# Narrower waits on reused PSUM banks in a graph-attention kernel on eight cores

## The chip, the cores and the metric

The kernel runs on all 8 NeuronCores of one Trainium2 chip. Each core works on 2 of the 16 graphs and no core exchanges data with another. The metric is the device time in microseconds of the slowest core. The engines are called by the names of the profile: PE (matrix multiplies and transposes), PEld (its weight loads), DVE (vector), ACT (scalar), POOL (GpSimd) and SP (which issues DMAs).

## What is computed

Two residual layers on x (16 graphs, 512 nodes, 384 features), with adj a sparse 512 x 512 matrix per graph:

```python
h = relu(layernorm(x))
q, k, v = heads(h @ Wq + bq), heads(h @ Wk + bk), heads(h @ Wv + bv)   # 12 heads of 32
s = q @ k.T / sqrt(32) + beta * adj
s = where(adj > 0, s, -9e15)
x = x + softmax(s) @ v

h = relu(layernorm(x))
for wl, bl, ws, bs, wr, br, g, be in layers:                            # 2 layers
    a = softmax(h @ h.T / sqrt(384)) * adj
    a = a / (a.sum(-1) + 1e-10)
    ctx = upper(a) @ (h @ wl.T + bl) + diag(a) * (h @ ws.T + bs) + lower(a) @ (h @ wr.T + br)
    h = relu(layernorm(ctx) * g + be)
x = x + h
```

## The kernel before

Each core has graphs b = 0 and b = 1. The work is cut into pieces, named kind.b.k, and each engine runs its own pieces in an order that is written out by hand (`PE_ORDER`, `ACT_ORDER`, `DVE_ORDER`, `POOL_ORDER`, `SP_ORDER`). The engines meet only through semaphores. The kinds that matter here:

- qk: a projection of 128 rows of q or k, 9 matmuls of 512 columns (L513). ACT makes the high fp16 half from the bank (L733), DVE the low half (L900).
- sc: scores of 4 heads for one block of 128 nodes, 12 matmuls (L631). They always go to banks 0, 1, 4 and 5 (`SCORE_BANKS`), one head to each. The next sc waits until all masks before it are done.
- ms: DVE adds the mask to one head's scores while it copies them out of the bank, and finds the row's largest (L792, with `neg_max`). It counts up `masked`. There are 48 to a graph, 96 in all, and they run in order.
- xp: ACT's exponential of one unit (L656).
- tu: PE turns (transposes) one unit of probabilities into a side bank (L519), and one engine copies it out to `pt`: ACT (L674) or, for the units listed in `VECTOR_TAKES`, DVE (L867). `pt_ready` is a pair of semaphores, one counted up by ACT and one by DVE.
- pv: probabilities times v for 4 heads (L576, or L564 for those steps whose probabilities were turned by DMA instead). ACT copies the result (L740). ot: PE turns that back (L582), DVE scales it (L919, L925), POOL adds it to x (L1093).
- u, wt, pr, cx: the second layer's score matrix, turned weights, projections (L513), and context (cx: 15 matmuls, L616), which DVE reads (L998) before the layer norm (L823 to L848).

Eight PSUM banks hold all of PE's results. Banks 2, 3, 6 and 7 are side banks from the start; the four score banks become side banks after the last sc (sc.1.11). `PE_BANKS` names the bank of each piece, and `place_banks` notes with it what the bank held before. `take_bank` (L494 to L507) is where PE waits until that is out of it.

There are 268 pieces on PE. In 72 of them the bank held a turned tile; in four (cx.0.5, pv.1.9, tu.1.46, ot.1.9) it is a score bank, taken for the first time as a side bank. `takes(b, k, v)` is the number of tiles that ACT (v = 0) or DVE (v = 1) has copied when tile k and all tiles before it in number are out. So for a bank that held tile k, the kernel before waits for the engine that copied k, and also for the other engine's copies of all tiles with a lower number.

These stretches of the orders are of use below:

```
PE    tu.0.15-16 ot.0.1 sc.0.5
PE    sc.0.10 ot.0.6 tu.0.37 qk.1.3 tu.0.38 sc.0.11 tu.0.39 pv.0.8-9 ot.0.7-8
DVE   ms.0.40-43 ot.0.6 tu.0.35 qk.1.3 tu.0.39 ms.0.44-45
PE    sc.1.11 cx.0.4-5 pv.1.8-9 ot.1.8 tu.1.44-46
DVE   ms.1.40-44 pr.0.23 ms.1.45 ot.1.6-7 cx.0.4 la.0.12 ms.1.46-47 cx.0.5
```

qk.1.3 goes to bank 3, which held tu.0.36 (copied by ACT). tu.0.35 is one of DVE's. tu.0.16 also goes to bank 3, which held tu.0.14 (copied by ACT); tu.0.13 is one of DVE's. cx.0.5 goes to bank 0, whose last scores are read by ms.1.44.

Of the kernel before, what the change touches and what calls it, by code (L numbers as in the profile page):

```python
# [26 lines left out]
B, N, D = GRAPHS // CORES, 512, 384  # L27
# [4 lines left out]
G = P // HD  # L32
UNITS = H * T
# [44 lines left out]
def is_crossed(kind, b, k):  # L78

    return (b, k // G) in CROSSED["steps"] if kind == "tu" else (b, k) in CROSSED.get(kind, ())  # L80
# [6 lines left out]
SCORE_BANKS, SIDE_BANKS = (0, 1, 4, 5), (2, 3, 6, 7)  # L87
# [137 lines left out]
def pieces_to(per, b, k):  # L225

    return [(bb, kk) for bb in range(b + 1) for kk in range(per if bb < b else k + 1)]
# [10 lines left out]
def turned_to(kind, b, k):  # L238

    return sum(not is_crossed(kind, *w) for w in pieces_to(PER[kind], b, k))  # L240
# [7 lines left out]
def taken_by_vector(i, n):  # L248
    return n in VECTOR_TAKES[i]


def takes(i, n, vector):

    return sum(taken_by_vector(a, m) == vector and not is_crossed("tu", a, m) for a, m in pieces_to(UNITS, i, n))
# [9 lines left out]
    return any((b, k) in CROSSED["steps"] for k in range(STEPS))  # L264


def bank_due(before):

    if before == "scores":
        return [("masked", B * UNITS)]  # L270
    kind, b, k = before
    if kind == "tu":
        return [(f"pt_ready_{name}", takes(b, k, v)) for v, name in enumerate(("act", "dve")) if takes(b, k, v)]
    return [(f"emptied_{kind}", turned_to(kind, b, k))]


def build(nc, x, adj, weights, rows, cols, beta, heads, out):
    ctx = ExitStack()
    with ctx:
# [3 lines left out]
        def sem(name):  # L283
            return ctx.enter_context(nc.semaphore(name))
# [72 lines left out]
        masked = sem("masked")  # L357
        exped = sem("exped")
        pt_ready = [sem("pt_ready_act"), sem("pt_ready_dve")]
# [117 lines left out]
        def wait_taken(eng, i, n):  # L477

            for vector in range(2):
                if takes(i, n, vector):  # L480
                    eng.wait_ge(pt_ready[vector], takes(i, n, vector))
# [15 lines left out]
        def _(pe):  # L497
            def take_bank(kind, b, k):

                bank, before = BANKS[kind, b, k]  # L500
                if before == "scores":
                    pe.wait_ge(masked, B * UNITS)
                elif before and before[0] == "tu":
                    wait_taken(pe, before[1], before[2])
                elif before:
                    pe.wait_ge(emptied[before[0]], turned_to(*before))
                return ps[:, bank, :]  # L507
# [14 lines left out]
            def piece(kind, b, k):  # L522
# [4 lines left out]
                elif (kind, b, k) == ("qk", 0, 0):  # L527
                    warm(WARM_FOLD)
                dst = take_bank(kind, b, k)
                if kind in ("h1", "xt"):  # L530

# [706 lines left out]
```

## Time and profile before

| | |
|---|---|
| time, median of 3 runs | 295.8 us (295.06 to 297.35) |
| time of the profiled execution | 295.58 us |
| span of its slowest core (core 4) | 293.8 us |
| spans of the eight cores | 288.6 to 293.8 us |
| busy on core 4: PE, DVE, ACT, POOL | 91%, 84%, 62%, 59% |
| PE matmuls, DVE instructions | 2611, 675 |

The time of an execution is the span of the slowest core and 1.7 us around it (295.58 - 293.84). A busy share says how full an engine is, not what holds the end; for that the waits and the timeline are read. An idle row in the profile gives, in brackets, how long the engine had nothing to do before the instruction, and what released it. "issue" there means that no engine's instruction could be named for it.

### The profile page before, as it was taken

The page shows a single profiled execution, that of the slowest core. Times are in us where ns is not written, and L with a number is a line of the kernel's source. Part 1 is how long each engine was busy: PE and PEld are TensorE (multiplying, and loading weights), DVE is VectorE, ACT ScalarE, POOL GpSimd, SP SyncE. Part 2 cuts the span into 40 slices and gives each one's busy share as a digit, 9 for nine tenths or more (in the row PEclk, how much of TensorE's full clock was granted, in tenths as well). Part 3 has the DMA queues.
Part 4 walks back from the last instruction along what each step waited for, and adds up shares of the span by engine and source line. Part 5 has one row for each costly group of instructions (what it writes and reads, how often), then busy time and mean ns, then how long its engine had stood idle before and what let it go on. Part 6 is the DMA issues. An engine that isn't in the chain of part 4 may idle for free.

```text
span 293.8 us, 7390 instructions; the slowest of 8 cores (288.6 to 293.8 us)
## 1 busy us (share of the span) xinstructions
PE 268.6 (91%) x2611; PEld 169.0 (58%) x2611; DVE 246.0 (84%) x675; ACT 181.0 (62%) x432; POOL 174.4 (59%) x218
## 2 busy tenths in 40 slices
PE   5889999999599999999899999969999969999880
PEld 1644677767267565666466675626665635665540
DVE  3769899998648998997999999865987999879786
ACT  1437999999649978696558699991413730135300
POOL 4799817818706999457824829883864223233663
PEclk9999999999779999999999999988999999999996
DMA  6997002224020383238830709661600052002342
GB/s 163 330 310 250 7 2 80 84 83 120 0 74 0 81 219 63 39 65 137 102 58 2 143 16 134 93 125 38 181 1 2 0 107 39 0 0 39 71 143 107
DMA packets 51716, 25.77 MB, mean 88 GB/s; under 512 B 43104, under 2 KB 49504, under 8 KB 51552
## 3 DMA queue, kind: packets, MB, share of 16 engines
q1 hardware_dynamic: 50528, 23.86, 35.7%
q10 hardware_dynamic: 1152, 1.45, 1.8%
q8 instruction: 21, 0.34, 0.5%
q14 instruction: 15, 0.12, 0.2%
HBM read 13.24 MB, written 1.57 MB: 50 GB/s over the span
## 4 chain that ended last, share of the span: by engine, by line
PE 69%; DVE 11%; issue 5%; ACT 5%; DMA 4%; POOL 3%; SPq 1%; ACTq 0%; DVEq 0%
PE ps L513 27%; PE ps L519 13%; PE ps L616 9%; PE ps L589 6%; PE ps L576 6%; PE ps L631 5%; DMA x_res<-in_x 4%; ACT sp L656 2%; POOL w L1072 2%; DVE ln_st L823 2%; ACT pt L674 1%; PE ps L564 1%; PE ps L582 1%; DVE xn L998 1%; DVE sp L792 1%
## 5 line engine op out<-in xcount | busy, mean ns | idle before, releaser
L513 PE MATMUL ps<-w,ht 128*128 128x384 f16 x432 | 73.8, 326 | 0.2
L656 ACT ACTIVATE sp<-sp,neg_max 128x512 f32<-128x512 f32 x96 | 68.6, 720 | 6.0 <-DVE neg_max L792 5.9
L792 DVE CUSTOM_DVE_ANT_0 sp<-ps,maskb 128x512 f32<-128x512 f32 x96 | 62.0, 685 | 4.0 <-PE ps L631 3.5
L513 PEld LDWEIGHTS ps<-w,ht 128*128 128x128 f16 x432 | 42.0, 98 | 26.5 <-issue 0.7
L1072 POOL TENSOR_TENSOR w<-hf,w 128x384 f16<-128x384 f32 x32 | 30.3, 957 | 39.2 <-ACT w L749 39.2
L519 PE MATMUL ps<-ident,sp 128*128 128x128 f32 x288 | 39.0, 278 | 0.3 <-issue 0.3
L519 PEld LDWEIGHTS ps<-ident,sp 128*128 128x128 f32 x288 | 32.6, 142 | 7.8 <-issue 3.8
L674 ACT ACTIVATE pt<-ps 128x512 f32<-128x512 f32 x58 | 32.0, 594 | 7.4 <-PE ps L519 7.4
L1076 POOL TENSOR_TENSOR nat<-sp,nat 128x512 f16<-128x512 f32 x24 | 28.2, 1187 | 5.9 <-ACT nat L665 5.9
L616 PE MATMUL ps<-w,wt 128*128 128x384 f16 x144 | 27.2, 332 | 3.0 <-DVE neg_max L792 2.9
L513 PE MATMUL ps<-h_t,w 128*128 128x512 f16 (+1 forms) x135 | 26.7, 353 | 3.2 <-issue 3.1
L749 ACT ACTIVATE w<-hf 128x384 f16<-128x384 f32 x32 | 16.2, 521 | 14.4 <-DVE hf L974 14.4
L1023 POOL TENSOR_SCALAR ln_ve<-ln_mv 128x1 f32<-128x1 f32 x32 | 7.9, 247 | 24.9 <-DVE ln_mv L825 23.5
L1026 POOL TENSOR_TENSOR ln_rs<-ln_ve,minus_half 128x1 f32<-128x1 f32 x32 | 20.7, 645 | 2.7
L616 PE MATMUL ps<-w,wd 128*128 128x384 f16 x96 | 19.2, 338 | 3.2 <-issue 2.3
L1093 POOL TENSOR_TENSOR x_res<-x_res,o_n 128x128 f32<-128x128 f32 x24 | 11.4, 482 | 17.7 <-DVE o_n L925 17.5
L616 PEld LDWEIGHTS ps<-w,wt 128*128 128x128 f16 x144 | 14.0, 99 | 13.4 <-DVE neg_max L792 3.3
L589 PE MATMUL ps<-ht 128*128 128x512 f16 (+3 forms) x144 | 21.5, 299 | 0.0
L513 PEld LDWEIGHTS ps<-h_t,w 128*128 128x128 f16 x135 | 11.8, 100 | 14.9 <-issue 5.8
L724 ACT ACTIVATE ht<-ps 128x384 f16<-128x384 f32 x16 | 7.5, 489 | 19.5 <-PE ps L519 19.5
L656 ACT ACTIVATION_READ_ACCUMULATOR sp<-sp,neg_max 128x1 f32 x96 | 18.9, 197 | 0.0
L576 PE MATMUL ps<-pt,v_nat 128*32 128x128 f32 x576 | 18.7, 275 | 0.0
(100 smaller groups left out, 502.6 us busy)
## 6 DMA issues: line engine op xcount, KB each, us to landing
u_sb<-in_weights SPq DMA_DIRECT2D x4, 576.0 KB, 6.3
adj_mix<-in_adj SPq DMA_DIRECT2D x2, 1024.0 KB, 6.8
row_t<-in_rows SPq DMA_DIRECT2D x1, 1920.0 KB, 14.0
adj_mix<-in_weights SPq DMA_DIRECT2D x3, 576.0 KB, 3.9
out<-x_res SPq DMA_DIRECT2D x8, 192.0 KB, 2.0
maskb<-in_adj SPq DMA_DIRECT2D x4, 256.0 KB, 10.5
maskb<-in_adj ACTq DMA_DIRECT2D x4, 256.0 KB, 2.9
pt<-in_weights SPq DMA_DIRECT2D x2, 384.0 KB, 10.6
```

The source lines that it names most:

```text
L513: last = nc.tensor.matmul(dst, left(c, a), right(c, b), start=(n == 0), stop=(n == len(terms) - 1))
L519: last = nc.tensor.transpose(dst[:, nodes(j)], src(j), ident[:, :])
L576: last = nc.tensor.matmul(dst[HD * g:HD * g + HD, 0:P], v_nat[:, c, P * m + HD * g:P * m + HD * g + HD], pt[:, (UNITS * b + G * k + g) % P ...
L589: last = nc.tensor.matmul(dst[:, P * t:N], ht[:, a, c, nodes(t)], ht[:, bb, c, P * t:N], start=(c == 0 and a == bb), stop=(c == C - 1 and ...
L616: last = nc.tensor.matmul(dst[:, 0:D], lhs, h16[:, side, bb, c, :], start=(n == 0), stop=(n == 3 * len(terms) - 1))
L656: nc.scalar.activation(sp[:, r, :], sp[:, r, :], ACT.Exp, bias=neg_max[:, n:n + 1], scale=-1.0, accum_out=z_att[:, n:n + 1]).then_inc(expe ...
L674: nc.scalar.activation(pt[:, (UNITS * b + k) % PT_RING, :], bank_of(kind, b, k), ACT.Copy).then_inc(pt_ready[0], 1)
L749: nc.scalar.activation(h16[:, mat, 0, t, :], hf[:, mat, :], ACT.Copy).then_inc(pr_hi, 1)
L792: nc.vector.tensor_tensor_reduce(sp[:, r, :], ps[:, SCORE_BANKS[n % G], :], maskb[:, t, :], -SCORE_SCALE, BIG, ALU.add, ALU.min, neg_max[: ...
L1026: nc.gpsimd.tensor_tensor(ln_rs[:, norm, t:t + 1], ve, minus_half[:, :], ALU.pow).then_inc(ln_inv[norm], 1)
L1072: nc.gpsimd.tensor_tensor(h16[:, mat, 1, t, :], hf[:, mat, :], h16[:, mat, 0, t, :], ALU.subtract).then_inc(pr_lo, 1)
L1076: nc.gpsimd.tensor_tensor(natural(kind, b, k)[:, N:], sp[:, (UNITS * b + k) % SP_RING, :], natural(kind, b, k)[:, 0:N], ALU.subtract).then ...
```

## The change

A bank that held a turned tile is waited for on one semaphore: that of the engine which copied that tile out. A score bank that is taken as a side bank is waited for up to the last mask that reads this bank (count 93 for bank 0, 94 for bank 1, 95 for bank 4, 96 for bank 5) where it was count 96 for all four. The function `bank_due`, which nothing calls, is taken out. Orders, banks and all computing stay as they are.

```diff
                 bank, before = BANKS[kind, b, k]
                 if before == "scores":
-                    pe.wait_ge(masked, B * UNITS)
+                    pe.wait_ge(masked, B * UNITS - G + SCORE_BANKS.index(bank) + 1)
                 elif before and before[0] == "tu":
-                    wait_taken(pe, before[1], before[2])
+                    vector = taken_by_vector(before[1], before[2])
+                    pe.wait_ge(pt_ready[vector], takes(before[1], before[2], vector))
                 elif before:
                     pe.wait_ge(emptied[before[0]], turned_to(*before))
                 return ps[:, bank, :]
```

`wait_taken`, as it was called here, waits on each of the two semaphores whose count is above zero (L481).

## Rows read from the trace of the kernel before

**Rows 1.** Cores: span, mean granted PE clock
```profile
core 1: 288.6 us, clock 0.992
core 4: 293.8 us, clock 0.974
core 5: 290.7 us, clock 0.993
```

**Rows 2.** Page, part 4: share of the span on the chain that ended last, by engine
```profile
PE 69%; DVE 11%; issue 5%; ACT 5%; DMA 4%; POOL 3%; SPq 1%; ACTq 0%; DVEq 0%
```

**Rows 3.** Waits of PE, core 4: waiter <- releaser: us in total, times, longest
```profile
PE ps L513 <- issue: 3.1, 1, 3.1
PE ps L616 <- DVE neg_max L792: 2.9, 1, 2.9
PE ps L616 <- issue: 2.3, 1, 2.3
```

**Rows 4.** Timeline, core 4: start, length, engine, line, operation [idle before <- releaser]
```profile
73.01 1.58 ACT L674 ACTIVATE pt<-ps 128x512 f32<-128x512 f32 x3
...
77.72 0.68 DVE L867 COPY pt<-ps 128x512 f32<-128x512 f32 x1
...
78.50 4.00 PE L513 MATMUL ps<-h_t,w 128*128 128x512 f16 x9 [3.09 <-issue]
...
87.07 0.44 PE L582 MATMUL ps<-ident,o_t 128*128 128x128 f32 x2
```

**Rows 5.** Timeline of the same stretch on core 1, all engines
```profile
76.09 0.72 ACT L656 ACTIVATE sp<-sp,neg_max 128x512 f32<-128x512 f32 x1
...
76.73 0.68 DVE L867 COPY pt<-ps 128x512 f32<-128x512 f32 x1
...
77.51 2.10 PE L513 MATMUL ps<-h_t,w 128*128 128x512 f16 x9 [3.09 <-issue]
...
79.71 0.69 ACT L733 ACTIVATE qk_next<-ps,col 128x512 f16<-128x512 f32 x1 [2.81 <-PE ps L513]
...
80.44 0.75 DVE L900 SCALAR_TENSOR_TENSOR qk_next<-ps,col,qk_next 128x512 f16<-128x512 f32 x1 [3.02 <-ACT qk_next L733]
...
83.39 0.44 PE L582 MATMUL ps<-ident,o_t 128*128 128x128 f32 x2
```

**Rows 6.** Windows, core 4: busy of each engine, granted PE clock, DMA
```profile
70.00:89.00 19.00, 15.91 (x208) 10.34 (x207) 12.31 (x35) 11.89 (x32) 9.53 (x10) 0.82 0.21 60
190.00:206.00 16.00, 13.10 (x151) 7.78 (x150) 9.76 (x31) 8.97 (x23) 10.44 (x15) 0.89 0.46 78
```

**Rows 7.** Timeline, core 4, from the last scores' masks to the next pv
```profile
191.48 0.69 DVE L792 CUSTOM_DVE_ANT_0 sp<-ps,maskb 128x512 f32<-128x512 f32 x1 [1.44 <-PE ps L631]
...
196.77 1.14 PE L616 MATMUL ps<-w,wt 128*128 128x384 f16 x3 [2.88 <-DVE neg_max L792]
...
200.94 0.85 PE L564 MATMUL ps<-pt,v 128*32 128x128 f16 x48
```

**Rows 8.** Timeline of the same stretch on core 1
```profile
193.15 0.66 PE L616 MATMUL ps<-w,wt 128*128 128x384 f16 x3 [2.88 <-DVE neg_max L792]
193.42 0.71 ACT L656 ACTIVATE sp<-sp,neg_max 128x512 f32<-128x512 f32 x1
...
195.69 0.85 PE L564 MATMUL ps<-pt,v 128*32 128x128 f16 x48
195.91 0.61 DVE L998 SCALAR_TENSOR_TENSOR xn<-hs,u_dia,ps 128x384 f32<-128x384 f32 x1 [2.82 <-PE ps L616]
...
196.59 0.28 ACT L740 ACTIVATE o_t<-ps 128x128 f32<-128x128 f32 x1 [2.37 <-PE ps L564]
```

**Rows 9.** Timeline, core 4, around tu.0.16
```profile
45.39 1.28 DVE L867 COPY pt<-ps 128x512 f32<-128x512 f32 x2
...
46.17 0.63 PE L519 MATMUL ps<-ident,sp 128*128 128x128 f32 x4 [0.28 <-issue]
```

**Rows 10.** Source L467, core 4: PE's semaphore instructions there, ns, first and last
```profile
L467 PEldq EVENT_SEMAPHORE  x39: 51/51/51, 16.3 to 270.2; - x39
```

More of the change, by code:

```diff
@@ L264, in split_graph @@
     return any((b, k) in CROSSED["steps"] for k in range(STEPS))
[L267 to L274, printed above, removed]
 def build(nc, x, adj, weights, rows, cols, beta, heads, out):
```

## The prediction

> **What bounds the kernel now.** I read the spans of the cores first, then the chain that ended last, then PE's waits, and last the timeline around each wait that the change touches.
>
> The spans run from 288.6 us on core 1 to 293.8 us on core 4 [rows 1]. The program is the same on each, so the reader should ask at once what core 4 has and core 1 has not. The mean granted clock says it: 0.974 against 0.992. Core 5 has a full clock too (0.993) and still needs 290.7 us; it is late from the start on, by its loads. So there are two kinds of loss, and the slowest core has the first kind.
>
> The chain goes through PE for 69% of the span and through DVE for 11%; "issue", time with no named releaser, is 5% [rows 2]. PE's own long waits after the start are three: 3.1 us before a projection (L513, "issue"), 2.9 us before a context product (L616, released by DVE's mask, L792), 2.3 us before another L616 ("issue") [rows 3]. The change can only help where a wait that it narrows is the one that came last. I went through all 76 pieces (72 turned banks, 4 score banks) and asked of each whether the count that is dropped was reached later than the count that is kept and later than PE's end of the piece before. That is so at three places.
>
> **Place 1, qk.1.3.** On core 4 PE stands idle for 3.09 us and starts at 78.50 [rows 4]. Its bank held tu.0.36, whose copy is the third of ACT's that end at 73.01 + 1.58 = 74.6 us, before PE went idle at 75.4. What ended the wait is DVE's copy L867 (tu.0.35), from 77.72 to 78.40: it has nothing to do with bank 3, but its number is lower. The profile names no releaser since the wait sits in a semaphore instruction ahead of the matmul; the ends of the copies give it away.
>
> With the narrow wait qk.1.3 starts 3.09 us earlier. What is late next? I use core 1, where the clock is full [rows 5]. PE would start at 74.42 and be done 2.10 later at 76.5. ACT is in exponentials until 76.09 + 0.72 = 76.8; then it takes the high half at 76.8 where it was 79.71, so it moves by 2.9 of PE's 3.09 (its idle time there, 2.81, is the bound from below). DVE ends the copy of tu.0.35 at 77.4 and takes the low half at once, at 77.5 where it was 80.44: 2.9 (idle there 3.02). Behind qk.1.3 PE has tu.0.38, sc.0.11, tu.0.39 and pv.0.8. sc.0.11 waits for ms.0.43, which stands on DVE ahead of tu.0.35, so it is done by 76.7. pv.0.8 does need tu.0.35, but that is there at 77.4, and PE gets to it only three pieces after qk.1.3. So nothing takes the place of the wait, and the PE start of ot.0.7 (83.39) moves by the whole 3.09. I take 3.1; bounds 2.8 and 3.1.
>
> On core 4 there is more. qk.1.3 takes 4.00 us there and 2.10 on core 1 [rows 4, 5]: in the window from 70 to 89 us the granted clock is 0.82 [rows 6], so for part of it PE ran at 1.2 GHz and not at 2.4, after the idle 3.09 us. From the start of qk.1.3 to ot.0.7 core 4 takes 87.07 - 78.50 = 8.57 us and core 1 83.39 - 77.51 = 5.88: 2.7 us that go with the stall.
>
> **Place 2, cx.0.5.** PE is idle for 2.88 us, then starts as DVE's mask ends [rows 7]. It waits for mask 96, as it goes to a score bank. Bank 0 was last read by ms.1.44, at 191.48 + 0.69 = 192.2, before PE went idle at 193.9. So the narrow wait is met. The other inputs of cx.0.5 are those of cx.0.4, which ran just before, and its own turned weights, three pieces of the second layer earlier.
>
> Next after it, on core 1 [rows 8]: PE gets to pv.1.8 at 195.69 - 2.88 = 192.8. DVE was idle for 2.82 us before it reads cx.0.5 (L998), but it still has ms.1.46 and ms.1.47 to do first, which end as PE's wait ended; so it moves by at most 2.82. ACT was idle for 2.37 us before it copies pv.1.8 (L740): it has the last exponential until 194.1, so it moves by 2.4 only. ot.1.8 needs that copy, but PE has pv.1.9 in between, which covers most of the difference. I take 2.7; bounds 2.4 and 2.9. pv.1.9, tu.1.46 and ot.1.9 come behind it on PE, when mask 96 is done in either kernel, and gain nothing of their own.
>
> On core 4 the clock is 0.89 in the window [rows 6], and cx.0.5 to pv.1.8 takes 200.94 - 196.77 = 4.17 where core 1 takes 195.69 - 193.15 = 2.54: 1.6 us more that go.
>
> **Place 3, tu.0.16.** PE is idle for 0.28 us and starts at 46.17; the first of DVE's two copies (tu.0.13) ends at 45.39 + 0.64 = 46.0 [rows 9]. Its own bank's copy, by ACT, is far ahead. I take 0.2; bounds 0 (the loads of weights in that stage may hold what follows) and 0.28.
>
> **The other 69 pieces** lose a wait that was met already, or none. For 68 of the 72 turned banks there is one wait less. A semaphore instruction of PE takes 51 ns [rows 10], so the bound is 68 x 0.051 = 3.5 us if each wait had its own and each lay on the path. I take 0: PE's sequencer runs ahead and does them while the matmuls of the piece before go on.
>
> The Trainium skill (Perfetto Trace Analysis, Identifying Dependency Chains) says that an instruction which waits on several engines may have EventSemaphore instructions put in front of it. Read as a price on every dropped wait it would make the time 3.5 us shorter, 283.0; the trace has such instructions at 51 ns each, and the sum is better made without them.
>
> **Moved or added**: nothing. No piece, copy or DMA changes its place on a queue, and no wait is new. ACT and DVE were idle at place 1 [rows 5], POOL is the engine that is least full, and all DMAs issued later hang on the same pieces, so I expect the gain of a place to be carried to the end.
>
> **Sum.** Each core saves 3.1 + 2.7 + 0.2 = 6.0 us. Core 4 also gets back 2.7 + 1.6 and comes to 293.8 - 10.3 = 283.5. Core 1 comes to 282.6. Core 5 had no clock to get back: 290.7 - 6.0 = 284.7, and it is now the slowest. The longest span falls by 293.8 - 284.7 = 9.1, and the time of the profiled execution, 295.58, to 286.5 us. The median of the runs before is 0.2 above that execution, which I leave out.
>
> **Rivals.**
> 1. *The forecast*, 286.5 us; its own range is 284.0 to 287.8 (at the low end the bounds in favour, 3.1 + 2.9 + 0.3, and no core later than core 1: 288.6 - 6.3 = 282.3, with the 1.7 around it 284.0; at the high end 2.8 + 2.4 + 0 on core 5, 287.2, and 0.6 for a core that starts still later). Chance 0.76.
> 2. *The clock still falls on the slowest core*, at another stall: the 2.3 us one is left [rows 3]. For: with full clock elsewhere the slowest core is the one with bad luck. Against: that stall cost no core its clock here. It costs what one fall costs, 1.6 to 2.7: 288.1 to 289.2 us. Chance 0.11.
> 3. *DVE takes place 1 back*: PE runs ahead, and then waits as long for DVE, which at 84% of the span is the next fullest and is busy until 77.4 in any case. Then the stall and its clock fall stay, and core 4 keeps only place 2 and 3: 293.8 - 2.7 - 1.6 - 0.2 = 289.3, time 291.1. Against it: the idle 3.02 and 2.81 us of DVE and ACT. Chance 0.07.
> 4. *It does nothing*, because a wait that is kept ends where the dropped one ended: 295.6 us. Against: the ends of the kept copies, above. Chance 0.04.
> 5. *Slower*: PE's work, now denser on all cores, is granted less clock in the stretch after 206 us, where PE sets the end. Core 4 lost 2.7 us in a window of 19 us at a mean of 0.82, that is 3.4 us of clock; to lose the 9.1 us that are won, the slowest core must lack about 9.1 x 3.4 / 2.7 = 11.5 us of clock there, a mean of 0.85 over the last 80 us. With twice that, the time is 304.7 us. Rows against it: falls stand only behind idle time in [rows 4, 6, 7]. Chance 0.02. The Trainium skill (TensorE: Matmul & The Clock Gate, Part 1) has a rule that speaks for it: cores of a die in dense matmuls together are held to 13/16 of the clock. By it the 91% of the span in which PE is busy would take 16/13 as long, about 62 us more. The trace does not bear it out: the eight means are 0.974 to 0.993.
>
> **How the numbers follow.** Time 286.5 us. The range is 284.0 to 289.8: the forecast's own and the whole of rival 2. About 1% is what a measurement here can tell from no change, so faster means under 292.8: cases 1 to 3, 0.94; within 1%: case 4, 0.04; slower: 0.02.
>
> **What would show it.** In the profile after, the wait of 3.1 before L513 and that of 2.9 before L616 from the mask are gone; qk.1.3 (L513 x9, 512 columns) takes 2.1 us on every core; the clock of all cores is near 0.99; from the DVE copy L867 to the next pv PE is idle for no more than 0.5 us at a time; core 5, or whichever starts latest, is the slowest at about 285. The spread of the spans shrinks from 5.2 us to about 2. Wrong would be: a new PE wait of 2 us or more between 74 and 90 us (rival 3), or a clock of 0.98 and less on the slowest core (rival 2).

## The result and the profile after

The changed kernel takes 287.69 us (median of 4 runs, 287.18 to 288.36) where the kernel before, beside it, takes 296.27 (4 runs, 295.06 to 297.35). The ratio is 0.9713, with a 95% interval of 0.9667 to 0.9758. The profiled execution took 287.58 us. The forecast was 286.5 with a range of 284.0 to 289.8. Now and then all four cores of one die run at a lower clock and the execution takes longer (304.9 us once for the kernel before, 329.6 us once for after_ms, with 0.82 to 0.85 on that die); the ratios leave such executions out.

The page of the profiled execution, slowest core (core 6): busy times, granted clock by slices, and shares of the chain that ended last (compare [rows 2]).

```profile
span 285.8 us, 7380 instructions; the slowest of 8 cores (282.2 to 285.8 us)
...
PE 266.3 (93%) x2611; PEld 168.6 (59%) x2611; DVE 245.2 (86%) x675; ACT 181.1 (63%) x432; POOL 173.9 (61%) x218
...
PEclk9999999999999999999999999999999979999996
...
PE 66%; DVE 13%; ACT 5%; issue 5%; DMA 4%; POOL 4%; SPq 2%; DVEq 0%; ACTq 0%
```

The work is the same (2611 matmuls, 675 DVE instructions); the span is 8.0 us shorter. One slice of the clock is still low, at 229 to 236 us, where the change did nothing. (The last slice reads 6 in the kernel before too; PE has hardly any work in it.) The cores, answering to [rows 1]:

```profile
core 0: 283.3 us, clock 0.993
core 1: 284.0 us, clock 0.987
core 2: 282.2 us, clock 0.992
core 3: 284.3 us, clock 0.987
core 4: 282.3 us, clock 0.991
core 5: 285.4 us, clock 0.987
core 6: 285.8 us, clock 0.986
core 7: 282.4 us, clock 0.991
```

The clocks fall into two groups, 0.991 to 0.993 and 0.986 to 0.987. So half of the cores still lose some clock, and the two slowest are among them. PE's waits on core 6, answering to [rows 3] (these lines stand nine lower in the changed kernel: L504 is L513 of before, L607 is L616, L622 is L631, L783 is L792):

```profile
PE ps L607 <- issue: 2.3, 1, 2.3
PE ps L622 <- DVE neg_max L783: 1.3, 1, 1.3
```

The 3.1 us one and the 2.9 us one are gone. What is left after the start is the 2.3 us one before cx.1.0, and 1.3 us before sc.1.6. Now place 1 on core 0, answering to [rows 4, 5]:

```profile
72.64 1.58 ACT L665 ACTIVATE pt<-ps 128x512 f32<-128x512 f32 x3
...
74.44 0.60 PE L510 MATMUL ps<-ident,sp 128*128 128x128 f32 x4
...
74.88 2.11 PE L504 MATMUL ps<-h_t,w 128*128 128x512 f16 x9
...
76.83 0.60 PE L510 MATMUL ps<-ident,sp 128*128 128x128 f32 x4
...
77.35 0.68 DVE L858 COPY pt<-ps 128x512 f32<-128x512 f32 x1
77.42 0.68 ACT L724 ACTIVATE qk_next<-ps,col 128x512 f16<-128x512 f32 x1
...
78.70 2.14 PE L567 MATMUL ps<-pt,v_nat 128*32 128x128 f32 x64
...
80.77 0.44 PE L573 MATMUL ps<-ident,o_t 128*128 128x128 f32 x2
```

tu.0.37 (74.44), qk.1.3 (74.88) and tu.0.38 (76.83) follow one another with no idle time, all of them ahead of DVE's copy of tu.0.35 (77.35), which used to hold qk.1.3. Each PE row starts 0.16 us before the end of the one above it (74.44 + 0.60 = 75.04 against 74.88): the ends of matmuls are modelled, and the rows overlap so where nothing waits. That 0.16 matters below. Place 2 on the same core, answering to [rows 7, 8]:

```profile
188.18 1.14 PE L607 MATMUL ps<-w,wd 128*128 128x384 f16 x6
...
189.98 0.69 DVE L783 CUSTOM_DVE_ANT_0 sp<-ps,maskb 128x512 f32<-128x512 f32 x1
190.22 0.85 PE L555 MATMUL ps<-pt,v 128*32 128x128 f16 x48
...
192.12 0.30 PE L573 MATMUL ps<-ident,o_t 128*128 128x128 f32 x1 [0.17 <-ACT o_t L731]
```

The context products run up to 190.2 without a pause, while the last masks are still being made. Place 3 answers to [rows 9]: the wait of 0.28 us before tu.0.16 is gone, and the timeline has tu.0.15 and 16 as one row of 1.04 us.

**The ledger by stretches.** The cores reach tu.0.12 up to 2.4 us apart in each of these two executions, so spans are a poor measure of one place. I took the time from one piece's first matmul to another's on each core. On cores with a full clock these agree to about 0.05 us over cores and kernels (the largest exception is the long stretch in the changed kernel, 104.48 on core 0 and 104.73 on core 3); the table gives the usual value:

| stretch (start to start) | before | after | won |
|---|---|---|---|
| tu.0.12 to tu.0.37 (place 3) | 32.78 | 32.28 | 0.50 |
| tu.0.37 to ot.0.7 (place 1) | 9.57; with a clock fall 10.9 to 12.5, on 6 of 8 cores | 6.32 | 3.25; with a fall 4.6 to 6.2 |
| ot.0.7 to cx.0.4 | 104.26 | 104.27 | 0 |
| cx.0.4 to ot.1.8 (place 2) | 9.69; with a fall 11.1 to 11.4, on 3 of 8 | 6.87 | 2.82; with a fall 4.3 to 4.5 |
| ot.1.8 to cx.1.0 | 36.69 | 36.68 | 0 |
| cx.1.0 to cx.1.7 | 43.87 | 43.86; with a fall 45.2, on 4 of 8 | 0, or -1.33 |

A core with a full clock wins 0.50 + 3.25 + 2.82 = 6.57 us. The clock falls of before at places 1 and 2 are gone from all cores, and a smaller one has come on four of them behind the 2.3 us stall. Here is that stall's end on core 6 and on core 0 (PE alone), and the window around it (columns as in [rows 6]):

```profile
230.02 2.08 PE L607 MATMUL ps<-w,wd 128*128 128x384 f16 x6 [2.29 <-issue]
231.89 2.85 PE L607 MATMUL ps<-w,wt 128*128 128x384 f16 x12
...
225.00:240.00 15.00, 12.71 (x70) 7.24 (x69) 12.75 (x37) 3.55 (x6) 5.16 (x8) 0.89 0.37 70
```
```profile
228.80 1.14 PE L607 MATMUL ps<-w,wd 128*128 128x384 f16 x6 [2.29 <-issue]
229.77 2.31 PE L607 MATMUL ps<-w,wt 128*128 128x384 f16 x12
...
225.00:240.00 15.00, 12.55 (x77) 7.18 (x75) 13.97 (x39) 2.79 (x5) 4.79 (x8) 1.00 0.37 72
```

Both cores stood idle for the same 2.29 us. Core 6 then takes 2.08 us for six matmuls that take core 0 1.14: the lower level, 1.2 GHz, against 2.4. The clock of 0.89 over 15 us is 15 x 0.11 = 1.65 us of lost clock, about 3.3 us at the lower level. It costs 1.33 us, since a part of it falls on time in which PE would have waited anyway: core 0's second row takes 2.31 us, where 12 such matmuls that nothing holds take 2.11, and core 0 idles 0.12 us more before cx.1.2. Together that is the missing 0.32. The Trainium skill (TensorE: Matmul & The Clock Gate, Part 1) reckons such a penalty as the throttled time times the share of clock that is missing. By it the fall would cost 1.65 us here, an estimate; the stretches show 1.33, and the measurement decides.

### The profile page after: what moved, and what is told of

It is laid out like the page before. It is cut to its first block, busy times and chain, and to the rows that moved or that the text cites. A ratio compares the mean times of both kernels' runs of the same rounds, so it can differ in the third digit from the quotient of the medians.

```text
span 285.8 us, 7380 instructions; the slowest of 8 cores (282.2 to 285.8 us)
## 1 busy us (share of the span) xinstructions
PE 266.3 (93%) x2611; PEld 168.6 (59%) x2611; DVE 245.2 (86%) x675; ACT 181.1 (63%) x432; POOL 173.9 (61%) x218
## 4 chain that ended last, share of the span: by engine, by line
PE 66%; DVE 13%; ACT 5%; issue 5%; DMA 4%; POOL 4%; SPq 2%; DVEq 0%; ACTq 0%
PE ps L504 25%; PE ps L510 14%; PE ps L607 8%; PE ps L580 7%; PE ps L622 5%; PE ps L567 5%; DMA x_res<-in_x 4%; POOL w L1063 2%; ACT sp L647 2%; DVE ln_st L814 1%; DVE hf L965 1%; DVE sp L783 1%; ACT pt L665 1%; PE ps L573 1%; SPq L1145 1%
## 5 line engine op out<-in xcount | busy, mean ns | idle before, releaser
L504 PE MATMUL ps<-w,ht 128*128 128x384 f16 x432 | 73.8, 326 | 0.2
L783 DVE CUSTOM_DVE_ANT_0 sp<-ps,maskb 128x512 f32<-128x512 f32 x96 | 62.0, 684 | 3.9 <-PE ps L622 3.0
L504 PEld LDWEIGHTS ps<-w,ht 128*128 128x128 f16 x432 | 42.0, 98 | 26.5 <-issue 0.7
L510 PE MATMUL ps<-ident,sp 128*128 128x128 f32 x288 | 38.4, 276 | 0.0
L607 PE MATMUL ps<-w,wt 128*128 128x384 f16 x144 | 26.7, 332 | 0.0
L504 PE MATMUL ps<-h_t,w 128*128 128x512 f16 (+1 forms) x135 | 24.8, 336 | 0.3 <-issue 0.3
L607 PE MATMUL ps<-w,wd 128*128 128x384 f16 x96 | 19.2, 338 | 3.2 <-issue 2.3
L607 PEld LDWEIGHTS ps<-w,wt 128*128 128x128 f16 x144 | 14.3, 100 | 9.8 <-issue 1.4
L965 DVE SCALAR_TENSOR_TENSOR hf<-ps,row_t 128x384 f32<-128x384 f32 x32 | 17.1, 548 | 1.8 <-PE ps L504 1.2
L1084 POOL TENSOR_TENSOR x_res<-x_res,o_n 128x128 f32<-128x128 f32 x24 | 11.4, 484 | 11.7 <-DVE o_n L916 11.5
```

The lines of the kernel that those rows point to most:

```text
L504: last = nc.tensor.matmul(dst, left(c, a), right(c, b), start=(n == 0), stop=(n == len(terms) - 1))
L510: last = nc.tensor.transpose(dst[:, nodes(j)], src(j), ident[:, :])
L607: last = nc.tensor.matmul(dst[:, 0:D], lhs, h16[:, side, bb, c, :], start=(n == 0), stop=(n == 3 * len(terms) - 1))
L783: nc.vector.tensor_tensor_reduce(sp[:, r, :], ps[:, SCORE_BANKS[n % G], :], maskb[:, t, :], -SCORE_SCALE, BIG, ALU.add, ALU.min, neg_max[: ...
L965: nc.vector.scalar_tensor_tensor(out=hf[:, mat, :] if mat < 2 else hs[:, t, :], in0=src[:, 0:D], scalar=1.0 / W_SCALE, in1=row_t[:, b_mix( ...
```

## The experiments

Eleven kernels were run, in three groups, each group on one chip beside the kernel before: p1_qk13, p2_scores, p3_rest and fill_before (before: 296.05 us); p1b_two, after_fill, after_wd and after_ms (296.3); after_same, fill9_same and fill14 (296.83).

### One place at a time

**p1_qk13**: the kernel before, with the narrow wait for qk.1.3 alone.

```diff
+                elif before and before[0] == "tu" and (kind, b, k) == ("qk", 1, 3):
+                    vector = taken_by_vector(before[1], before[2])
+                    pe.wait_ge(pt_ready[vector], takes(before[1], before[2], vector))
                 elif before and before[0] == "tu":
                     wait_taken(pe, before[1], before[2])
```

> The kernel before with one narrow wait alone: qk.1.3 waits for ACT's copy of tu.0.36, the other 75 pieces wait as before. Theory (three stalls, each worth its own length, clock falls that follow them): PE's idle 3.09 us before qk.1.3 is gone and the 2.88 us before cx.0.5 stays. A core with full clock is 3.1 us shorter (about 285.5 to 287.6 us), a core that had a clock fall behind the first stall gets back 1.6 to 2.7 us more. The fall behind cx.0.5 (1.6 us) stays on some cores, so the slowest core is at about 288 to 289.5 us, the time 290 to 291, ratio 0.980 to 0.985. Rival (DVE takes the place back): PE waits 2 us or more between 74 and 90 us at another piece, ratio 0.995 to 1.0. Rival (dropped wait instructions matter): ratio 1.0, as only one of 68 is dropped.

Measured: 293.74 us (292.13 to 294.48), ratio 0.9912 (0.9879 to 0.9945). The gain is less than expected. PE, and DVE's copy of tu.0.35, on core 4 at the place:

```profile
73.65 0.60 PE L522 MATMUL ps<-ident,sp 128*128 128x128 f32 x4
74.09 2.11 PE L516 MATMUL ps<-h_t,w 128*128 128x512 f16 x9
...
76.56 0.68 DVE L870 COPY pt<-ps 128x512 f32<-128x512 f32 x1
...
77.34 0.63 PE L522 MATMUL ps<-ident,sp 128*128 128x128 f32 x4 [1.15 <-issue]
...
81.31 0.44 PE L585 MATMUL ps<-ident,o_t 128*128 128x128 f32 x2
```

qk.1.3 starts at once, but now the next piece, tu.0.38, is idle for 1.15 us. It starts 0.1 us after the end of DVE's copy of tu.0.35 (76.56 + 0.68 = 77.24), the very copy that held qk.1.3 before. tu.0.38's bank held tu.0.37, which ACT copies; its wide wait asks DVE for the same count that qk.1.3's did. So the stretch takes 81.31 - 73.65 = 7.66 us: 1.91 won of 3.25. Besides, six of the eight cores have a clock fall at the stall of place 2 (190 to 194 us), core 1 among them. It is the slowest, with a mean clock of 0.979: it has one more fall at 23.6 us, during the start.

**p1b_two**: the same with tu.0.38's wait narrow too.

```diff
-                elif before and before[0] == "tu" and (kind, b, k) == ("qk", 1, 3):
+                elif before and before[0] == "tu" and (kind, b, k) in (("qk", 1, 3), ("tu", 0, 38)):
```

> The kernel before with two narrow waits: qk.1.3 and tu.0.38. With qk.1.3 alone PE idled 1.15 us before tu.0.38, and the stretch from tu.0.37 to ot.0.7 took 7.66 us where a core with full clock takes 9.57 before and 6.32 after the whole change. Theory (tu.0.38's wide wait for DVE's copy of tu.0.35, met in the kernel before only since qk.1.3 had already waited for it, took the place over): with both narrow the stretch is 6.32 us, no idle PE over 0.3 us in it, 3.25 us less than before. Ratio 0.984 to 0.991, since falls of the clock behind cx.0.5 stay. Rival (some other of the 67 dropped waits is the one): 7.66 us again.

Measured: 290.94 us (290.91 to 291.05), ratio 0.9826 (0.978 to 0.9872). PE on core 5:

```profile
73.98 0.60 PE L522 MATMUL ps<-ident,sp 128*128 128x128 f32 x4
74.42 2.11 PE L516 MATMUL ps<-h_t,w 128*128 128x512 f16 x9
76.36 0.60 PE L522 MATMUL ps<-ident,sp 128*128 128x128 f32 x4
...
80.30 0.44 PE L585 MATMUL ps<-ident,o_t 128*128 128x128 f32 x2
```

The stretch is 6.32 us, on all eight cores, as in the changed kernel. Place 1 needs exactly two narrow waits: 1.91 us from the first, 1.34 from the second. The ratio lies a little under its expectation of 0.984 to 0.991, which the interval reaches. No core has a clock fall at place 1 now; five still have one at place 2.

**p2_scores**: the kernel before, with the score banks' narrow wait alone.

```diff
-                    pe.wait_ge(masked, B * UNITS)
+                    pe.wait_ge(masked, B * UNITS - G + SCORE_BANKS.index(bank) + 1)
```

> The kernel before with the score banks' part of the change alone (counts 93 to 96). Theory: the idle 2.88 us before cx.0.5 is gone and with it the clock falls at 196 us, PE idles some 0.2 us before ot.1.8 in its place (ACT still has its last exponentials); the 3.09 us before qk.1.3 stays, with its clock falls. Each core is 2.7 to 2.9 us shorter, those with a fall at 196 us 1.6 more: slowest core 289 to 291 us, time 291 to 292.5, ratio 0.984 to 0.990. Rival (ACT or DVE takes all of it back): ratio 0.997 to 1.003 and an idle PE of 2 us soon after cx.0.5.

Measured: 292.93 us (291.12 to 293.5), ratio 0.9881 (0.9829 to 0.9934). PE on core 3, place 1 and then place 2:

```profile
77.55 2.10 PE L513 MATMUL ps<-h_t,w 128*128 128x512 f16 x9 [3.09 <-issue]
...
192.69 0.85 PE L564 MATMUL ps<-pt,v 128*32 128x128 f16 x48
```

The stall of place 1 is there, and at place 2 pv.1.8 starts with no idle time before it or before the products ahead of it. The stretch of place 2 is 6.87 us (6.76 on core 5), 2.82 less, and no other stretch changes but by the clock: this edit stands by itself. Cores 0, 5 and 7 have a clock fall at cx.1.0 (45.0 to 45.2 us where 43.9 is usual).

**p3_rest**: all turned banks narrow but that of qk.1.3; score banks as before.

```diff
+                elif before and before[0] == "tu" and (kind, b, k) != ("qk", 1, 3):
+                    vector = taken_by_vector(before[1], before[2])
+                    pe.wait_ge(pt_ready[vector], takes(before[1], before[2], vector))
```

> The kernel before with every turned bank narrow but that of qk.1.3, and the score banks as before: 67 of the 68 dropped waits, some ten semaphore instructions fewer on PE. Theory (a wait that was met costs nothing): both long stalls stay at 3.09 and 2.88 us, tu.0.16 comes 0.3 to 0.4 us earlier, and that is all: ratio 0.998 to 1.000. Rival (each semaphore instruction costs 51 ns on the path): 0.5 us for ten instructions and up to 3.5 us for 68 waits, ratio 0.986 to 0.998, and the gaps between PE's pieces are shorter all over.

Measured: 296.05 us (293.99 to 297.56, 10 runs), ratio 0.9998 (0.9963 to 1.0032). PE's waits on core 2:

```profile
PE ps L516 <- issue: 3.1, 1, 3.1
PE ps L619 <- DVE neg_max L795: 2.9, 1, 2.9
...
PE ps L619 <- issue: 2.3, 1, 2.3
```

Both large stalls stay. The stretch of place 3 is 32.29, all 0.50 us of that place, which the slowest core's time does not resolve; no other stretch on a core with full clock is shorter. So dropping a wait that was met costs and gives nothing that shows. The rival is ruled out too. With the 67 waits only ten semaphore instructions are gone from PE, and all ten stood between ot.0.7 and cx.0.4 (130 before, 120 here). At 51 ns each [rows 10] that stretch would be 0.5 us shorter, and it is 104.27 us where it was 104.26. But tu.0.38 is among these pieces. Its narrow wait is worth 0 here, behind qk.1.3's wide one, and 1.34 us in p1b_two.

### What the stalls take by the clock

**fill_before**: the kernel before, with 13 matmuls of 512 columns put ahead of qk.1.3's wait and 12 ahead of cx.0.5's. They write banks that are free by then and their results are overwritten, so nothing of the computation changes. The stalls stay in place, but PE is busy in them.

```diff
+                if (kind, b, k) == ("qk", 1, 3):
+                    pe.wait_ge(pt_ready[0], takes(0, 36, False))
+                    fill(3, 13)
+                elif (kind, b, k) == ("cx", 0, 5):
+                    pe.wait_ge(masked, B * UNITS - G + 1)
+                    fill(0, 12)
                 dst = take_bank(kind, b, k)
```

`fill(bank, count)`, here and below, issues `count` such matmuls of `tri` by `tri`, each with start and stop.

> The kernel before, its waits as wide as before, with extra matmuls of 512 columns whose result is overwritten: 13 in bank 3 before the wide wait of qk.1.3 and 12 in bank 0 before that of cx.0.5. They fill the idle time with work and leave the pieces where they are. Theory (the clock falls follow from PE's idle time): granted clock full at 78 us and at 196 us on all eight cores, qk.1.3 takes 2.1 us on every core, and a core's span is that of a core without a fall, 288.6 to 290.7 us with the jitter of the start: time 290.5 to 293, ratio 0.982 to 0.992, spread of the spans about 2 us. Rival (the falls have nothing to do with the idle time): falls in the same places, ratio 1.000 or a little over.

Measured: 293.35 us (292.72 to 295.42, 8 runs), ratio 0.992 (0.9887 to 0.9953). The two windows of [rows 6] and a later one, on core 4:

```profile
70.00:89.00 19.00, 18.71 (x272) 12.62 (x272) 14.93 (x42) 14.58 (x39) 10.46 (x11) 1.00 0.22 61
190.00:206.00 16.00, 15.71 (x190) 10.13 (x191) 12.17 (x33) 8.35 (x22) 11.33 (x17) 1.00 0.42 74
230.00:245.00 15.00, 12.70 (x70) 7.24 (x68) 12.71 (x37) 3.52 (x7) 5.08 (x8) 0.89 0.38 72
```

The clock is 1.00 in both windows on all eight cores, where it was 0.82 and 0.89; and the stretches take 9.57 and 9.69 us, what an undisturbed core took before. So the falls at places 1 and 2 came from PE's idle time in the stalls, and they alone were worth 0.8% (0.47 to 1.13) of the slowest core's time, some 2.4 of the 8.6 us. The gain is at the small end of what was expected. One reason shows in the third row: cores 4 and 6 have a fall behind the 2.3 us stall, where no core of the kernel before had one. Such a fall does not need the earlier ones to be gone, for core 7 of p3_rest has one at all three stalls; but it is seen more often without them, as the last section counts.

### The stall that is left

**after_fill**: the changed kernel, with nine such matmuls ahead of cx.1.0.

```diff
                 dst = take_bank(kind, b, k)
+                if (kind, b, k) == ("cx", 1, 0):
+                    fill(BANKS[kind, b, k][0], 9)
```

> The changed kernel with 9 extra matmuls of 512 columns, overwritten later, in front of cx.1.0, where PE idles 2.29 us and half of the cores then lose their clock. Theory: no clock fall near 230 us on any core, cx.1.0 to cx.1.7 takes 43.9 us on all cores where it takes 45.2 behind a fall; the slowest core is 0.5 to 1.3 us shorter: time 286.3 to 287.2 us, ratio to before 0.965 to 0.970. Rival (the fall comes from something else): falls stay, ratio as the changed kernel, 0.971.

Measured: 285.86 us (285.46 to 287.11), ratio 0.9659 (0.9621 to 0.9698). PE on core 1:

```profile
227.36 2.10 PE L633 MATMUL ps<-tri 128*128 128x512 f16 x9
229.71 1.14 PE L609 MATMUL ps<-w,wd 128*128 128x384 f16 x6 [0.24 <-issue]
```

The nine take 2.10 of the 2.29 us, and cx.1.0 starts as late as it did, to about 0.1 us. No core has a fall there: the sum of the six stretches is 230.2 to 230.4 us on all eight, where in the changed kernel it is 230.3 to 230.5 on the four cores without a fall and 231.6 to 232.3 on the four with one.

Is that seen in the time of the slowest core too? Three kernels on another chip were to tell: **after_same**, the changed kernel again with no edit, **fill9_same**, which is after_fill again, and **fill14**, with 14 matmuls, more than the stall has room for.

> The changed kernel unaltered, beside the two below on the same chip. 287.2 to 288.2 us, with a clock fall near 230 us on some of the eight cores.

> The changed kernel with the 9 extra matmuls before cx.1.0. Theory: no clock fall near 230 us on any core; 1.0 to 1.8 us shorter than the changed kernel on this chip. Rival (the first measurement was luck of the start-up jitter): within 0.5 us of it.

```diff
-                    fill(BANKS[kind, b, k][0], 9)
+                    fill(BANKS[kind, b, k][0], 14)
```

> The same with 14 extra matmuls, 5 x 0.216 = 1.1 us more work, of which some 0.3 us still fits into the idle time that 9 leave. Theory: the fall of the clock stays away, and cx.1.0 starts about 0.7 us later than in the kernel above, on every core: 0.4 to 0.8 us longer than with 9, still shorter than the changed kernel. Rival (DVE sets the pace behind cx.1.0, so that a later start costs nothing): as with 9.

Measured: after_same 286.56 us (285.75 to 288.81), ratio 0.9679 (0.9636 to 0.9722), with a fall at cx.1.0 on cores 2, 3, 4 and 7; fill9_same 286.24 (285.88 to 287.66), ratio 0.9664 (0.963 to 0.9698), with none; fill14 287.53 (286.1 to 288.25), ratio 0.9696 (0.966 to 0.9732).

By the time, fill9_same and after_same are 0.3 us apart and can't be told from one another; the 1.0 to 1.8 us that were expected do not show. By the stretches they can be told: fill9_same has 230.3 us again (230.45 on core 7).

fill14 has 230.5, only 0.2 more, less than the 0.4 to 0.8 that was expected. Its cx.1.0 does start 0.7 us later, as expected, but 0.5 of that is made up before cx.1.7 (43.52 us where fill9_same takes 43.99), as the rival had it. The rest of its 1.3 us over fill9_same is not in the stretches. In the profiled execution it is in the start: core 4, the slowest, has a clock fall at 23.5 us, behind a wait of 1.95 us, and reaches tu.0.12 only at 44.46. In the profiled executions of all these kernels a core reaches tu.0.12 between 40.4 and 43.6 us, and the four cores with such a fall (this one, core 1 of p1_qk13, cores 1 and 6 of after_wd) between 44.5 and 44.8; no edit here touches that part.

**after_wd**: the changed kernel, with DVE's wd.1.0, which cx.1.0 waits for, moved ahead of ex.1.2.

```diff
-    ... wt.1.1 pr.1.10 ex.1.2 wd.1.0 wt.1.2
+    ... wt.1.1 pr.1.10 wd.1.0 ex.1.2 wt.1.2
```

> The changed kernel with one piece moved on DVE: the masked diagonal block wd.1.0, for which cx.1.0 waits 2.29 us, runs ahead of ex.1.2 and not behind it. Theory: the stall is cut to about 1.3 us by what is late next, POOL's last low half (pr_lo, 0.95 us earlier), the gain of 1 us goes on only if ex.1.2, now 0.5 us later, does not hold cx.1.2: 0.5 to 1.0 us on every core, fewer clock falls: time 286.0 to 287.2. Rival (DVE sets the pace of the stage behind, so that ex.1.2 gives it back): no difference but the falls, 286.8 to 287.7.

Measured: 286.95 us (286.61 to 288.49), ratio 0.9691 (0.965 to 0.9732), in the range of both the theory and the rival. PE, and DVE's masked blocks (wd), on core 1:

```profile
229.53 0.67 DVE L481 TENSOR_TENSOR wd<-wt,tri 128x256 f16<-128x256 f16 x2 [1.22 <-DMA wt<-nat]
...
230.42 1.14 PE L607 MATMUL ps<-w,wd 128*128 128x384 f16 x6 [1.46 <-POOL w L1063]
...
231.39 1.63 PE L607 MATMUL ps<-w,wt 128*128 128x384 f16 x9
...
234.10 0.48 DVE L481 TENSOR_TENSOR wd<-wt,tri 128x256 f16<-128x256 f16 x2
...
234.79 0.65 PE L607 MATMUL ps<-w,wt 128*128 128x384 f16 x3 [1.78 <-issue]
```

The stall shrinks from 2.29 to 1.46 us, and one of 1.78 opens 15 matmuls later, before cx.1.1. The profile names POOL for the first and nothing for the second; the ends of the blocks tell otherwise. In the changed kernel cx.1.0 starts 0.21 us after the end of wd.1.0 (228.59 and 228.80 on core 0). Here it starts 0.22 us after it (230.20 and 230.42), where POOL's last low half has been done since 229.86, and cx.1.1 starts 0.21 us after the end of wd.1.1 (234.58 and 234.79). So DVE's blocks hold both.

wd.1.0, moved ahead, idles 1.22 us for the DMA that it reads, time in which DVE did ex.1.2 before, and all that stands behind it on DVE, wd.1.1 too, comes later for that: 7.24 us after the start of pr.1.11, where it was 6.34. The sum of the stretches is 231.25, 0.9 more than without a fall in the changed kernel. The wait moved, and grew. The theory had POOL as the next limit and missed. No core has a clock fall at either stall.

**after_ms**: the changed kernel, with ms.1.23 moved ahead of wd.0.2 and wd.0.3, to end the 1.35 us wait before sc.1.6.

```diff
-    ot.1.0-1 ms.1.20-22 wd.0.2-3 ms.1.23 cx.0.0-1 ...
+    ot.1.0-1 ms.1.20-23 wd.0.2-3 cx.0.0-1 ...
```

> The changed kernel with one piece moved on DVE: ms.1.23 runs ahead of wd.0.2 and wd.0.3. PE idles 1.35 us before sc.1.6, which waits for that mask. Theory: the 1.35 us is gone, cx.0.2 and cx.0.3 still find their blocks ready (they come 0.7 us later on DVE, PE gets to cx.0.2 more than 1 us after that), 1.3 to 1.5 us on every core: time 286.0 to 286.6, ratio to before 0.964 to 0.968. Rival (the mask is used no sooner, since ACT or the next masks hold the stage): a new wait of 1 us or more within 10 us, time as the changed kernel, 287.2 to 288.2.

Measured: 287.59 us (286.7 at the least), ratio 0.9706 (0.9663 to 0.975), no gain. PE in the changed kernel, and in after_ms, both on core 0:

```profile
139.81 0.83 PE L622 MATMUL ps<-qk_next 32*128 32x512 f16 x12 [1.35 <-DVE neg_max L783]
```
```profile
137.52 0.82 PE L622 MATMUL ps<-qk_next 32*128 32x512 f16 x12
139.42 0.66 PE L510 MATMUL ps<-ident,sp 128*128 128x128 f32 x4 [1.07 <-DVE xn L989]
```

The wait before sc.1.6 is gone, and tu.1.21 behind it waits 1.07 us for a bank that DVE has yet to read. The stretch from ot.0.7 to cx.0.4 stays at 104.21 against 104.27: this time a new wait takes the old one's place, and the expectation missed.

**The best version** is after_fill, 0.9659 and 0.9664 of the time before in its two runs. Against the changed kernel the gain is shown by stretches (1.3 us on half the cores), not by the time of the slowest core.

## Why the prediction was right, and where it was off

**The places.** There are three, as forecast. All that was named as evidence for places 1 and 2 is in the profile: the 3.1 and 2.9 us waits are gone, qk.1.3 takes 2.1 us on all cores, DVE and ACT move with it, and ot.1.8 is held 0.17 us by ACT's copy of pv.1.8, the small part that was to be given back. No other stretch changes but for the clock, so the gain is carried to the end. The undoing of single parts (p1b_two, p2_scores, p3_rest) shows each place's share. Rival 3 (DVE takes place 1 back), rival 4 (nothing happens) and rival 5 (slower by the clock) are out.

**The sizes.** "Place 2, I take 2.7" measured 2.82, within its bounds of 2.4 and 2.9. "Place 1, bounds 2.8 and 3.1" measured 3.25, above its upper bound, and "place 3, I take 0.2; bounds 0 and 0.28" measured 0.50, also above. The mistake is the same in both: the bracket of an idle row counts from the modelled end of the last matmul, and a piece that nothing holds starts 0.16 us before that end. A PE wait of 3.09 in the profile is thus worth 3.25, and one of 0.28 is worth 0.44; 0.06 us of place 3 stays without a cause. Place 2 has the same 0.16 (2.88 is worth 3.04), less 0.22 that ot.1.8 gives back. The sum for a core is 6.57, not 6.0.

**"The other 69 pieces lose a wait that was met already, or none".** This is the step whose reasoning failed, though it did no harm to the sum. It was read from the trace of before, in which PE reaches tu.0.38 late because qk.1.3 had waited for the same copy. A met wait behind a stall is met only as long as the stall is there. With qk.1.3 narrow, tu.0.38's old wait would have held PE for 1.15 us (p1_qk13). The change drops both, so the sum for place 1 was right, but the statement "nothing takes the place of the wait" is true of the whole change alone, and its parts don't add: 1.91 for the first, 0 for the second without it, 3.25 for both.

**The clock.** "Against: that stall cost no core its clock here" was the argument that held rival 2 at 0.11. It rested on one execution, and it failed: rival 2 came in, on half of the cores, at the stall that it named. It cost 1.33 us and not 1.6 to 2.7. Its sign, a clock of 0.98 or less on the slowest core, is not there in the profiled execution (0.986) and is in one of the other three (0.980). The forecast had "the clock of all cores is near 0.99" and no further fall; that its number still was near is in part luck, and has three terms. Core 5 of before, at 290.7, was to be the slowest with 284.7. In the profiled execution core 6 is the slowest, and it reached tu.0.12 at 43.60 where core 5 had done so at 43.15: +0.45. The fall adds 1.3. The larger gain takes 0.57. Together 284.7 + 0.45 + 1.3 - 0.57 = 285.9, and the span is 285.8. How late the slowest core starts is chance, and the larger gain hides a good part of the fall. The time moved by 8.6 us where 9.1 were forecast, and the spread of the spans is 3.6 us where "about 2" was said; without the falls it would be some 2.4 (284.6 on core 6 to 282.2). The upper end of the range, 289.8, is 0.6 above the 289.2 that rival 2 works out; the prediction gives no reason for it.

**What stays open.** Which cores have a fall behind the 2.3 us stall differs from one execution to the next, and no run tells what picks them. The 0.2 us of fill14 and the 0.06 of place 3 are too small to follow.

## What to carry to other kernels

A wait that is too wide is found by setting the end of each copy beside the waiter and asking which semaphore count came last, not by the releaser that the profile names ("issue" at place 1, POOL in after_wd where it was DVE). Before a wait is priced at nothing since it was met, ask what made its engine late: behind a stall, the next wait on the same count inherits it, so all waits on that count have to be narrowed together. Judge such an edit by stretches between two pieces on cores with a full clock, and look after each removed stall for the clock at the stalls that are left.

## What the runs showed of the hardware that was not expected

- The same 2.29 us of idle PE before cx.1.0 was followed by a clock fall on some cores and not on others: none in the kernel before, 1 of 8 in each of p1_qk13, p1b_two and p3_rest, 3 in p2_scores, 2 in fill_before, 4 in after_ms and in each of two profiles of the changed kernel. So with the stall at place 2 left idle it was 3 of 32 cores, and with that stall gone or filled 17 of 40. Why is not shown. Filled with nine matmuls the stall at cx.1.0 had none, on 8 of 8 cores, twice.
- A fall at cx.1.0 is about 3.3 us at 1.2 GHz and costs 1.33 us; at place 2 one cost 1.3 to 1.7 over all kernels (and 2.9 on two cores where the lower level lasted twice as long). At place 1 of core 4 the lost clock was 19 x 0.18 = 3.4 us [rows 6], so PE was at the lower level for twice as long, and it cost 2.7.
- A stretch of 104 us, with all engines at work in it, took 104.21 to 104.33 us on the eight cores before the change. What spreads the cores is mostly when they start, and the clock.
- Matmuls for filling that outlast their stall by 0.9 us (14 take 3.19 us, the stall 2.29) made the stretches only 0.2 us longer.
